# Four attention blocks in one launch: loads, normalisations and GpSimd's work of the first front in another order, statistics behind each output turn, normalised tiles one maximum later

## The chip, the cores and the metric

One core of one Trainium2 chip runs the whole program in one launch. The metric is device time in microseconds (us), the median of three runs. The profile is one further execution, taken by the hardware profiler. Names of engines: PE is TensorE (PEld its weight loads), DVE is VectorE, ACT is ScalarE, POOL is GpSimd, SP is SyncE, which here does nothing but start DMAs (SPq in the rows).

## The reference

The input is x of 16 batches, 512 tokens, 256 features, in fp32. Four residual blocks follow one another, each with 16 heads of 16 features over the 512 tokens of its own batch:

```python
x = x + attn_a(layernorm(x))   # causal, with biases               (stage 0)
x = x + ffn(layernorm(x))      # attention split in two classes     (stage 1)
x = x + attn_b(layernorm(x))   # rotary positions, no causal mask   (stage 2)
x = x + ffn(layernorm(x))      # as stage 1                         (stage 3)
```

In the split block a token's class comes from its similarity to a given vector g (`g_info` in the reference, `guide` in the kernel), scaled by the smallest and largest similarity over all batches. So the stages before (0 and 2) must be done for all batches before the classes of the next stage are known. `layernorm` is (x - mean) / sqrt(var + eps) without weights.

## The kernel before

**Stages and bodies.** The program walks the four stages; in each it runs a body for each of the 16 batches. A body has 16 slots. In a slot PE computes for one head, which runs six ahead (`AHEAD`), four tiles of scores (queries by keys) into two small PSUM tiles (`scores`, L1233), and DVE takes the negated maximum of each row (`maximum`, L899). In the same slot PE computes the transposed scores of heads whose maxima are known (`scores_t`, L1264), ACT the exponential (L1100), and PE the product with the values of an earlier slot's heads (`output_sums`, L1285). The maximum of tile t must be done before PE may write tile t + 2, since there are two `scores` tiles.

**Turns.** Everything else that PE does for a batch shares one PSUM tile, `turn_ps`, and is written out by hand as turns in slots (`TURNS_FIRST`, `TURNS_LATER`): `out` is the output projection (PE L1362, DVE adds it to the residual at L972), `nx` the transposition of the normalised rows for the next stage (PE L1291, ACT copies), `nq` and `nv` its projections (L1315, L1322), `sh` the transposition of the maxima (L1333), `sim` and `simt` the similarities. PE takes a turn at place 0 of a slot behind the score tiles 0 and 1 of the slot, at place 1 behind tile 3. A turn waits for its input and for the turn before it to be read out. All engines run their instructions in program order.

**The front.** What makes a batch ready for a stage is called its front: load x (`load_x`, SP L579), `statistics` (DVE: four `bn_stats`, L849, and four aggregations, L856), `deviation` (POOL: L719 adds eps, L721 raises to -0.5, result `rstd`), `normalise` (DVE: four tiles of `xn`, L867), two transpositions, projections to k, q and v, then `prepare` (POOL L751, L753, L755: three large subtractions that split k or q into three bf16 parts), a store of the parts to DRAM and a load of them in the stacked layout (`load_stacks`, SP L585 and L592, 36 DMAs for a batch). In the causal stage a batch's own front (`OWN`) runs 2 or 3 batches ahead. The front for the next stage (`NXT`) runs in the body after the batch's own, on its residual `x_res`: the tables `NXT_STATS_AT` and `NXT_NORMALISE_AT` name the slot and tile of the maximum behind which DVE does each piece. There it normalises behind the four maxima of slot 8, and the turn `nx` 0 stands at place 0 of slot 9. 46 bodies have such a piece: 15 in stage 0, 15 in stage 1, 16 in stage 2. For the last batch of stages 0 and 2 it is done in `finish`, after the body, as `layer_norm`. At the beginning nothing is running yet: `first` does the fronts of batches 0 and 1, and PE's first score tile waits for all 36 stack loads.

**The order of the beginning.** SP issues the load of x for batch 0, six early loads (weights of k, q, v, biases), 24 more constants, then x for batch 1 (it waits until `xn` of batch 0 is made, since there is one tile `x_new`). DVE does the layer norms of batches 0 and 1, two small steps on vector g (`guide_products`, L834, L836), waits there for POOL's power of it (L789), multiplies (L839), takes the v turns of batch 0, then the layer norm of batch 2. POOL does `deviation` of 0 and 1, g's power, `prepare` k and q of batch 0, `deviation` of 2, `prepare` of batch 1.

What decides the order inside a body are these few lines of DVE's stream:

```python
if m:
    maximum(B + m[0], m[1], t)
...
normal(slot, t)          # statistics or normalise, as the tables say
```

and PE's wait at the turn:

```python
if k in ("xt", "nx"):
    pe.wait_ge(xn_done.sem, xn_done.after(B, FRONT_OF[k]))
```

## Time and profile before

| | |
|---|---|
| median of three runs | 4611.26 us (4603.99, 4611.26, 4611.65) |
| the profiled execution's own time | 4602.96 us |
| its span | 4601.2 us |
| mean granted TensorE clock | 0.976 of full |
| PE busy | 4315.3 us, 94% |
| DVE busy | 3146.4 us, 68% |
| ACT busy | 2501.0 us, 54% |
| POOL busy | 1656.6 us, 36% |
| first score tile of PE starts at | 73.34 us |

Busy is the union of an engine's instructions in the span. The profiled execution's time is its span and what lies around it, 1.8 us. "Waits" in the rows are idle times of an engine with the event that ended them. A later instruction on the same engine can start before the one before it has ended, so the distance from start to start counts, not the duration alone.

### The profile page before, as it was taken

How to read it: one execution, taken by the hardware profiler on the slowest of the kernel's cores; microseconds unless marked ns; L12 is line 12 of the kernel's file. 1: busy time of each engine (PE TensorE's matmuls, PEld its weight loads, DVE VectorE, ACT ScalarE, POOL GpSimd, SP SyncE). 2: the span in 40 equal slices, each digit the busy share in tenths (PEclk: the TensorE clock that was granted, in tenths of full speed). 3: DMA queues.
4: the chain of work that ended last, by engine and by line, in shares of the span. 5: the costliest groups of instructions: out<-in, count | busy, mean ns of one | idle time of the engine just before them, and what ended most of it. 6: DMA issues, size and time to landing. Idle time of an engine off the chain costs nothing.

```text
span 4601.2 us, 70665 instructions
## 1 busy us (share of the span) xinstructions
PE 4315.3 (94%) x26116; PEld 1911.4 (42%) x26116; DVE 3146.4 (68%) x6572; ACT 2501.0 (54%) x3362; POOL 1656.6 (36%) x922
## 2 busy tenths in 40 slices
PE   5999999999789999999999999999999699999999
PEld 2555555555324333343433334334333233333333
DVE  3665656656277777777777767767776388888886
ACT  2555555555345555555555566566666266666665
POOL 3356565564414443535353343343343300000000
PEclk8999999999889999999999999999999799999999
DMA  6454454554332434243433433433433233333331
GB/s 156 137 171 143 147 175 139 170 144 128 103 95 79 135 91 123 86 123 100 110 111 99 134 113 106 128 112 106 128 113 106 87 85 94 94 94 90 89 93 34
DMA packets 302610, 525.56 MB, mean 114 GB/s; under 512 B 58360, under 2 KB 236476, under 8 KB 285884
## 3 DMA queue, kind: packets, MB, share of 16 engines
q1 hardware_dynamic: 259772, 485.39, 36.5%
q10 hardware_dynamic: 42496, 35.66, 2.4%
q8 instruction: 209, 3.42, 0.3%
q14 instruction: 133, 1.09, 0.1%
HBM read 317.30 MB, written 201.46 MB: 113 GB/s over the span
## 4 chain that ended last, share of the span: by engine, by line
PE 77%; DVE 16%; issue 3%; POOL 1%; ACT 1%; DMA 1%; SPq 1%; POOLq 0%; DVEq 0%
PE o_ps L1285 18%; PE scores L1233 17%; DVE neg_max L899 11%; PE scores_t L1264 11%; PE turn_ps L1315 10%; PE turn_ps L1291 6%; PE turn_ps L1362 5%; PE turn_ps L1322 5%; PE turn_ps L1327 1%; DVE xn L867 1%; PE scores L1236 1%; PE scores_t L1267 1%; PE turn_ps L1333 1%; DVE shift_parts L911 1%; DVE shift_parts L909 1%
## 5 line engine op out<-in xcount | busy, mean ns | idle before, releaser
L899 DVE TENSOR_REDUCE neg_max<-scores 128x1 f32<-128x512 f32 (+3 forms) x4096 | 2457.9, 634 | 1098.8 <-PE scores L1233 671.6
L1100 ACT ACTIVATE probs<-scores_t 128x1024 f32<-128x1024 f32 (+2 forms) x2048 | 1850.9, 943 | 1117.9 <-PE scores_t L1264 879.1
L1233 PE MATMUL scores<-k_stack,q_stack 98*128 98x512 bf16 (+4 forms) x4096 | 1296.6, 370 | 122.2 <-DVE neg_max L899 51.8
L1264 PE MATMUL scores_t<-q_stack,k_stack 100*128 100x512 bf16 (+3 forms) x4096 | 1029.4, 362 | 4.0 <-DMA q_stack<-shift_rows 3.4
L1285 PE MATMUL o_ps<-probs,values 128*32 128x512 f32 (+1 forms) x8192 | 1014.3, 566 | 0.1
L1233 PEld LDWEIGHTS scores<-k_stack,q_stack 96*128 96x128 bf16 (+1 forms) x4096 | 362.0, 97 | 1341.0 <-DVE neg_max L899 1072.4
L1264 PEld LDWEIGHTS scores_t<-q_stack,k_stack 100*128 100x128 bf16 x4096 | 393.8, 98 | 443.9 <-issue 120.8
L751 POOL TENSOR_TENSOR parts<-qk_f,parts 128x1024 bf16<-128x1024 f32 x128 | 272.9, 2132 | 477.6 <-ACT parts L1145 455.0
L771 POOL TENSOR_TENSOR sim_inv<-sim_parts,minus_half 128x64 f32<-128x64 f32 x32 | 337.6, 10551 | 195.5 <-DVE sim_parts L981 195.5
L764 POOL TENSOR_TENSOR x_res<-x_res,o_bias_s 128x1024 f32<-128x1024 f32 x32 | 75.7, 2365 | 918.5 <-DMA x_res<-x_after 918.5
L719 POOL TENSOR_SCALAR var_eps<-mean_var 128x4 f32<-128x4 f32 x64 | 14.6, 228 | 993.7 <-DVE mean_var L856 993.7
L1141 ACT ACTIVATE qk_f<-turn_ps 128x512 f32<-128x512 f32 x192 | 114.6, 597 | 327.9 <-PE turn_ps L1315 327.8
L755 POOL TENSOR_TENSOR parts<-rest,parts 128x1024 bf16<-128x1024 f32 x128 | 273.8, 2139 | 10.0
L753 POOL TENSOR_TENSOR rest<-qk_f,parts 128x1024 f32<-128x1024 f32 x128 | 272.7, 2130 | 10.0
L1285 PEld LDWEIGHTS o_ps<-probs,values 128*32 128x32 f32 x8192 | 166.8, 108 | 201.7 <-issue 130.8
L1236 PE MATMUL scores<-causal_qk,ident_b 128*128 128x128 bf16 x1024 | 215.8, 221 | 0.0
L1267 PE MATMUL scores_t<-causal_kq,ident_b 128*128 128x128 bf16 x1024 | 192.3, 220 | 0.0
L739 POOL TENSOR_TENSOR rest<-qk_f,sin_t 128x1024 f32<-128x1024 f32 x32 | 75.3, 2354 | 267.9 <-ACT qk_f L1141 265.6
L1153 ACT COPY v_stage<-turn_ps 128x256 f32<-128x256 f32 x192 | 62.1, 375 | 200.5 <-PE turn_ps L1322 200.5
L1107 ACT COPY out_sums<-o_ps 128x512 f32<-128x512 f32 x256 | 151.1, 590 | 33.9 <-PE o_ps L1285 33.9
L1291 PE MATMUL turn_ps<-ident,out_sums 128*128 128x128 f32 x1024 | 156.4, 275 | 2.9 <-ACT out_sums L1107 2.1
L972 DVE TENSOR_TENSOR x_res<-turn_ps,x_res 128x512 f32<-128x512 f32 x128 | 88.5, 691 | 82.1 <-PE turn_ps L1362 82.1
(113 smaller groups left out, 4112.6 us busy)
## 6 DMA issues: line engine op xcount, KB each, us to landing
q_stack<-q_parts SPq DMA_DIRECT2D x1536, 64.0 KB, 2.6
values<-v_stage SPq DMA_DIRECT2D x64, 1024.0 KB, 4.0
values<-values SPq DMA_DIRECT2D x64, 1024.0 KB, 6.1
k_parts<-parts SPq DMA_DIRECT2D x192, 256.0 KB, 2.8
q_parts<-parts SPq DMA_DIRECT2D x192, 256.0 KB, 4.3
k_stack<-k_parts SPq DMA_DIRECT2D x256, 192.0 KB, 3.2
k_stack<-k_parts SPq DMA_DIRECT2D x256, 128.0 KB, 3.2
x_after<-x_res ACTq DMA_DIRECT2D x48, 512.0 KB, 2.9
```

What stands on the lines that cost most here:

```text
L751: last = nc.gpsimd.tensor_tensor(middle, x, high, ALU.subtract)
L753: last = nc.gpsimd.tensor_tensor(rest[:, :, :], x, high, ALU.subtract)
L755: last = nc.gpsimd.tensor_tensor(low, rest[:, :, :], middle, ALU.subtract)
L771: nc.gpsimd.tensor_tensor(sim_inv[:, :], sim_parts[:, 1, :], minus_half[:, :], ALU.pow).then_inc(sim_pow.sem, 1)
L899: nc.vector.tensor_reduce(neg_max[:, h % G, t:t + 1], bank[:, 0:n], AX.X, ALU.max, negate=True).then_inc(max_done.sem, 1)
L1100: nc.scalar.activation(probs[c][:, h % G, 0:n], st[i][:, 0:n], ACT.Exp).then_inc(exp_done.sem, 1)
L1233: last = nc.tensor.matmul(bank[:, 0:n], q[0:r, h, t * P:(t + 1) * P], k[0:r, h, 0:n], start=True, stop=kind != CAUSAL)
L1236: last = nc.tensor.matmul(bank[:, t * P:(t + 1) * P], ident_b[:, :], causal_qk[:, :], start=False, stop=True)
L1264: last = nc.tensor.matmul(st[i][:, off:off + L - q0], k[0:ROWS, h, kt * P:(kt + 1) * P], q[0:ROWS, h, q0:L], start=True, stop=kind != CAUSAL)
L1285: last = nc.tensor.matmul(o_ps[VW * h:VW * (h + 1), q0:L], values[B.n % 2][:, kt, G * g + h, :], probs[kt // 2][:, h, off:off + L - q0], s ...
L1291: last = nc.tensor.transpose(turn_ps[:, t * P:(t + 1) * P], tile(t), ident[:, :])
L1315: last = nc.tensor.matmul(turn_ps[:, :], weight[:, kt, m * P:(m + 1) * P], xn_t[:, kt, :], start=kt == 0, stop=kt == KT - 1)
```

## The change

It does five things.

1. SP loads x of batch 1 directly behind the early loads and ahead of the 24 constants.
2. POOL does `prepare` of k of batch 0 before `deviation` of batch 1, then `prepare` of q, then `deviation` of batch 2, then batch 1's two `prepare`s, and only then g's power.
3. DVE leaves vector g until behind the layer norm of batch 2, and its last multiplication until behind the first 24 maxima.
4. `NXT_NORMALISE_AT` moves each of the four tiles of `xn` by one maximum: behind tiles 1, 2, 3 of slot 8 and tile 0 of slot 9.
5. In `finish` DVE takes the statistics of tiles 0 and 1 behind the first output turn and those of 2 and 3 behind the second.

Nothing is added or left out. The instruction counts are the same.

```diff
--- before.py
+++ after.py
@@ -106,7 +106,7 @@
 
 
 NXT_STATS_AT = {(6, 0): 0, (6, 2): 1, (7, 0): 2, (7, 1): 3, (7, 2): T}
-NXT_NORMALISE_AT = {(8, t): t for t in range(T)}
+NXT_NORMALISE_AT = {(8, 1): 0, (8, 2): 1, (8, 3): 2, (9, 0): 3}
 X_STATS_AT = {(9, 0): 0, (9, 1): 1, (9, 2): 2, (9, 3): 3, (10, 0): T}
 X_NORMALISE_AT = {(11, t): t for t in range(T)}
 EXTRA_AT = 1
@@ -652,7 +652,6 @@
 
             def first(B):
                 if B.s == 0:
-                    load_x(B + 1)
                     for side in "kq":
                         store_parts(B, OWN, side)
                     store_values(B, OWN)
@@ -701,6 +700,7 @@
             load_x(Batch(0, 0))
             for dst, src in early:
                 sp.dma_start(dst, src).then_inc(early_in, 16)
+            load_x(Batch(0, 1))
             for dst, src in loads:
                 sp.dma_start(dst, src).then_inc(consts_in, 16)
             run(sp, first, body, finish)
@@ -783,16 +783,16 @@
             def first(B):
                 if B.s == 0:
                     deviation(B, OWN)
+                    prepare(B, OWN, "k")
                     deviation(B + 1, OWN)
+                    prepare(B, OWN, "q")
+                    deviation(B + 2, OWN)
+                    for side in "kq":
+                        prepare(B + 1, OWN, side)
                     rest_in(pool)
                     pool.wait_ge(g_step, 2)
                     nc.gpsimd.tensor_tensor(guide_norms[:, 0, :], guide_norms[:, 1, :], minus_half[:, 0:H],
                                             ALU.pow).then_inc(g_step, 1)
-                    for side in "kq":
-                        prepare(B, OWN, side)
-                    deviation(B + 2, OWN)
-                    for side in "kq":
-                        prepare(B + 1, OWN, side)
                 else:
                     pool.wait_ge(c_ext, class_count(B))
                     nc.gpsimd.partition_all_reduce(all_extremes[:, :], extremes[:, :], P,
@@ -830,11 +830,13 @@
             for i in range(2):
                 nc.vector.memset(qx[i][0:PARTS, :, :, :], 0.0).then_inc(preset, 1)
             nc.vector.memset(sim_rows[:, :], 0.0).then_inc(preset, 1)
-            def guide_products():
+            def guide_squares():
                 nc.vector.tensor_tensor(guide_square, guide, guide, ALU.mult).then_inc(g_step, 1)
                 dve.wait_ge(g_step, 1)
                 nc.vector.tensor_reduce(guide_norms[:, 1, :], guide_square.rearrange("p (h c) -> p h c", h=H),
                                         AX.X, ALU.add).then_inc(g_step, 1)
+
+            def guide_weights():
                 dve.wait_ge(g_step, 3)
                 nc.vector.tensor_tensor(guide_sel[:, :, 0:H], guide_sel[:, :, 0:H],
                                         guide_norms[:, 0, :].unsqueeze(1).broadcast_to([P, KT, H]), ALU.mult).then_inc(g_step, 1)
@@ -1024,12 +1026,15 @@
             def first(B):
                 if B.s == 0:
                     layer_norm(B, OWN)
-                    layer_norm(B + 1, OWN)
-                    rest_in(dve)
-                    guide_products()
+                    for piece in range(T + 1):
+                        statistics(B + 1, OWN, piece)
+                    for t in range(T):
+                        normalise(B + 1, OWN, t)
                     take_turn(B, "v", 0)
                     take_turn(B, "v", 1)
                     layer_norm(B + 2, OWN)
+                    rest_in(dve)
+                    guide_squares()
                 else:
                     find_classes(B)
                 for h in range(AHEAD):
@@ -1041,6 +1046,8 @@
                         shift(B, 0)
                     if h == G:
                         take_turn(B, "sh", 0)
+                if B.s == 0:
+                    guide_weights()
                 register_queries(B)
 
             def body(B):
@@ -1080,8 +1087,14 @@
                 for k, i in finish_turns(B.s):
                     if k in DVE_TURNS:
                         take_turn(B, k, i)
-                    if (k, i) == ("out", 1) and has_next(B.s):
-                        layer_norm(B, NXT)
+                    if has_next(B.s) and (k, i) == ("out", 0):
+                        for piece in (0, 1):
+                            statistics(B, NXT, piece)
+                    if has_next(B.s) and (k, i) == ("out", 1):
+                        for piece in range(2, T + 1):
+                            statistics(B, NXT, piece)
+                        for t in range(T):
+                            normalise(B, NXT, t)
 
             run(dve, first, body, finish)
```

DVE's stream in stage 2, from the aggregation of a batch's statistics on (`neg_max<-scores` are the maxima, slots 7, 8 and 9; `xn` the normalised tiles). Before:

```order
L856 BN_AGGR mean_var<-bn 128x2 x4
L899 TENSOR_REDUCE neg_max<-scores1 128x1
L899 TENSOR_REDUCE neg_max<-scores0 128x1
L867 TENSOR_SCALAR xn<-x_res,mean_var,rstd 128x256
L899 TENSOR_REDUCE neg_max<-scores1 128x1
L867 TENSOR_SCALAR xn<-x_res,mean_var,rstd 128x256
L899 TENSOR_REDUCE neg_max<-scores0 128x1
L867 TENSOR_SCALAR xn<-x_res,mean_var,rstd 128x256
L899 TENSOR_REDUCE neg_max<-scores1 128x1
L867 TENSOR_SCALAR xn<-x_res,mean_var,rstd 128x256
L899 TENSOR_REDUCE neg_max<-scores0 128x1
```

The maxima are tile 3 of slot 7, tiles 0 to 3 of slot 8 and tile 0 of slot 9. With the change:

```order
L858 BN_AGGR mean_var<-bn 128x2 x4
L901 TENSOR_REDUCE neg_max<-scores1 128x1
L901 TENSOR_REDUCE neg_max<-scores0 128x1
L901 TENSOR_REDUCE neg_max<-scores1 128x1
L869 TENSOR_SCALAR xn<-x_res,mean_var,rstd 128x256
L901 TENSOR_REDUCE neg_max<-scores0 128x1
L869 TENSOR_SCALAR xn<-x_res,mean_var,rstd 128x256
L901 TENSOR_REDUCE neg_max<-scores1 128x1
L869 TENSOR_SCALAR xn<-x_res,mean_var,rstd 128x256
L901 TENSOR_REDUCE neg_max<-scores0 128x1
L869 TENSOR_SCALAR xn<-x_res,mean_var,rstd 128x256
L901 TENSOR_REDUCE neg_max<-scores1 128x1
```

The last `xn` now stands behind the maximum of tile 0 of slot 9. PE's stream is the same in both: the turn `nx` 0 stands behind the score tiles 0 and 1 of slot 9.

DVE's beginning, before (`att` holds vector g there):

```order
L867 TENSOR_SCALAR xn<-x_new,mean_var,rstd 128x256 x4
L834 TENSOR_TENSOR att<-att 128x256
L836 TENSOR_REDUCE guide_norms<-att 128x16
L839 TENSOR_TENSOR guide_sel<-guide_sel,guide_norms 128x2x16
L939 TENSOR_TENSOR v_stage<-turn_ps,v_bias 128x16x16 x4
```

The first row is batch 1's. With the change, from the same row on:

```order
L869 TENSOR_SCALAR xn<-x_new,mean_var,rstd 128x256 x4
L941 TENSOR_TENSOR v_stage<-turn_ps,v_bias 128x16x16 x4
L851 BN_STATS bn<-x_new 128x6 x4
L858 BN_AGGR mean_var<-bn 128x2 x4
L869 TENSOR_SCALAR xn<-x_new,mean_var,rstd 128x256 x4
L834 TENSOR_TENSOR att<-att 128x256
```

Vector g's three steps have left the place between `xn` of batch 1 and the v turns of batch 0.

POOL's beginning with the change, from batch 0's deviation on:

```order
L719 TENSOR_SCALAR var_eps<-mean_var 128x4
L721 TENSOR_TENSOR rstd<-var_eps,minus_half 128x4
L751 TENSOR_TENSOR parts<-qk_f,parts 128x2x512
L753 TENSOR_TENSOR rest<-qk_f,parts 128x1024
L755 TENSOR_TENSOR parts<-rest,parts 128x2x512
L719 TENSOR_SCALAR var_eps<-mean_var 128x4
L721 TENSOR_TENSOR rstd<-var_eps,minus_half 128x4
L751 TENSOR_TENSOR parts<-qk_f,parts 128x2x512
```

Before, both deviations and g's power (L789) stood ahead of the first L751. Now batch 1's deviation stands between k and q of batch 0.


## Rows read from the trace of the kernel before

**Rows 1.** The chain that ended last, by engine, from the page.

```profile
PE 77%; DVE 16%; issue 3%; POOL 1%; ACT 1%; DMA 1%; SPq 1%; POOLq 0%; DVEq 0%
```

**Rows 2.** Timeline of the first front: start us, us, engine, line, op, tiles, [idle before].

```profile
25.76 1.41 DVE L849 BATCH_NORM_STATS2 bn<-x_new 128x6 f32<-128x256 f32 x4 [12.22 <-DMA x_new<-x]
...
26.45 0.62 ACT L1145 CAST parts<-qk_f 128x512 bf16<-128x512 f32 x1
...
34.28 2.12 POOL L751 TENSOR_TENSOR parts<-qk_f,parts 128x1024 bf16<-128x1024 f32 x1
...
36.38 0.74 DVE L939 TENSOR_TENSOR v_stage<-turn_ps,v_bias 128x256 f32<-128x256 f32 x2
...
47.51 1.41 SPq L635 DMA_DIRECT2D q_parts<-parts  x3
...
48.96 0.51 SPq L640 DMA_DIRECT2D values<-v_stage  x1
...
51.26 1.96 SPq L585 DMA_DIRECT2D k_stack<-k_parts  x3
...
60.35 6.92 DVE L867 TENSOR_SCALAR xn<-x_new,mean_var,rstd 128x256 f32<-128x256 f32 x4 [1.47 <-POOL rstd L721]
...
73.34 0.27 PE L1233 MATMUL scores<-k_stack,q_stack 96*128 96x128 bf16 x1 [21.25 <-DMA q_stack<-q_parts]
```

**Rows 3.** Timeline, second batch of stage 2, slots 8 and 9.

```profile
2641.06 1.04 POOL L721 TENSOR_TENSOR rstd<-var_eps,minus_half 128x4 f32<-128x4 f32 x1
...
2642.13 0.41 DVE L867 TENSOR_SCALAR xn<-x_res,mean_var,rstd 128x256 f32<-128x256 f32 x1 [0.30 <-POOL rstd L721]
...
2642.61 0.39 PE L1233 MATMUL scores<-k_stack,q_stack 96*128 96x512 bf16 x1
...
2643.06 0.40 DVE L867 TENSOR_SCALAR xn<-x_res,mean_var,rstd 128x256 f32<-128x256 f32 x1
...
2643.38 0.68 DVE L899 TENSOR_REDUCE neg_max<-scores 128x1 f32<-128x512 f32 x1
...
2643.99 0.40 DVE L867 TENSOR_SCALAR xn<-x_res,mean_var,rstd 128x256 f32<-128x256 f32 x1
...
2645.36 0.66 PE L1291 MATMUL turn_ps<-ident,xn 128*128 128x128 f32 x4
...
2647.37 1.29 DVE L899 TENSOR_REDUCE neg_max<-scores 128x1 f32<-128x512 f32 x2 [0.87 <-PE scores L1233]
```

**Rows 4.** The same slots: a batch of stage 0, then one of stage 1.

```profile
337.45 0.22 PE L1236 MATMUL scores<-causal_qk,ident_b 128*128 128x128 bf16 x1
...
337.83 0.55 DVE L899 TENSOR_REDUCE neg_max<-scores 128x1 f32<-128x384 f32 x1
...
339.54 0.28 DVE L899 TENSOR_REDUCE neg_max<-scores 128x1 f32<-128x128 f32 x1
...
339.68 0.66 PE L1291 MATMUL turn_ps<-ident,xn 128*128 128x128 f32 x4
...
1464.23 0.39 PE L1233 MATMUL scores<-k_stack,q_stack 98*128 98x512 bf16 x1
...
1466.95 0.66 PE L1291 MATMUL turn_ps<-ident,xn 128*128 128x128 f32 x4
```

**Rows 5.** Line L867: its instructions on `x_res`, and what its engine waited for.

```profile
L867 DVE TENSOR_SCALAR xn<-x_res,mean_var,rstd x192: 399/403/415, 193.3 to 3588.6; 128x256 f32<-128x256 f32 x192
...
  POOL rstd L721: 13.3, 22
```

**Rows 6.** Timeline of PE, the two output turns at stage 0's end.

```profile
1214.91 3.57 PE L1362 MATMUL turn_ps<-wo_causal,att_t 128*128 128x256 f32 x8 [0.68 <-ACT att_t L1157]
...
1219.26 1.99 PE L1362 MATMUL turn_ps<-wo_causal,att_t 128*128 128x256 f32 x8 [0.78 <-DVE x_res L972]
```

**Rows 7.** Stage 1: a wait of PE; then windows (PE, PEld, DVE, ACT, POOL busy, PEclk, DMA).

```profile
1418.25 0.23 PE L1333 MATMUL turn_ps<-ident_b,shift_parts 128*32 128x128 bf16 x1 [1.51 <-DVE shift_parts L911]
...
1416.00:1426.00 10.00, 8.40 (x40) 4.45 (x38) 6.30 (x12) 4.15 (x6) 9.62 (x5) 0.83 0.36 132
```

## The prediction

> **What bounds the kernel now.** I read the page's chain that ended last first: PE holds 77% of it and DVE 16% [rows 1]. So PE's stream sets the time, and wherever DVE is late with something that PE waits for, that lateness is added to it. Then I read the timeline where the change acts: the first 74 us, slots 8 and 9 of a body in each stage, and the end of stage 0.
>
> In the front the reader is to see a serial chain. Batch 1's x lands late, behind the constants (DVE idles 12.22 us for it at 25.76), POOL's `prepare` of k, whose input was complete at 26.45 + 0.62 = 27.07, starts only at 34.28, the parts of q are stored at 47.51, the stacks are loaded from 51.26 on, and PE starts at 73.34 [rows 2]. In slots 8 and 9 the reader is to see PE and DVE in lock step: DVE alternates a maximum and an `xn` tile, and PE's turn `nx` starts as soon as the fourth tile is done (the third starts at 2643.99, the fourth 0.92 later and takes 0.40, so it ends at 2645.31; `nx` starts at 2645.36) [rows 3]. There is no slack in that handover.
>
> **The tiles of `xn`, one maximum later.** It has two sides. In stage 2 DVE waits 0.30 us for `rstd` before the first tile [rows 3], in all 22 such waits are 13.3 us, the openings and ends of stages included [rows 5]. With a maximum more in front, those in bodies go. But the fourth tile now stands behind the maximum of tile 0 of slot 9, while PE's turn `nx` stands where it stood. PE will wait for one more maximum than now.
>
> Worked out for stage 2 [rows 3]. From start to start a maximum of 512 takes 2643.99 - 2643.38 = 0.61 and an `xn` tile 2643.38 - 2643.06 = 0.32. PE's tile 2 of slot 8 starts at 2642.61, held by the products before it, which the change doesn't touch. Its result is there after 0.39 and DVE takes it 0.05 later: 2643.05. Then DVE must do maximum 2, `xn` 1, maximum 3, `xn` 2, maximum 0 of slot 9: 3 x 0.61 + 2 x 0.32 = 2.47, then `xn` 3, 0.40, and PE starts 0.05 later: 2645.97 against 2645.36. The delay is 0.6 us, and the wait for `rstd` that is saved lies in it already. The same for stage 1, where no wait for `rstd` stands: 1464.23 + 0.44 + 2.47 + 0.45 = 1467.59 against 1466.95, again 0.6 [rows 4]. In stage 0 the maxima are of 384, 512 and 128 columns. Each is about 0.08 shorter from start to start than its duration: 0.47, 0.61 and 0.20 [rows 3, 4]. From the end of the mask matmul, 337.67, plus 0.05: 337.72 + 0.47 + 0.61 + 0.20 + 0.64 + 0.45 = 340.09 against 339.68, so 0.4 [rows 4]. The last two bodies of stage 0 have no x to normalise and wait for `rstd` longest; there loss and gain cancel by the same sum, and I take 0.
>
> Does the body give it back? DVE idles 0.87 us for PE soon behind `nx` [rows 3]. So DVE has no arrears there that PE's delay could hide: what follows is started by PE and moves with it, and ACT and POOL are fed by the same turns. I count it in full. `xn<-x_res` has 192 instructions [rows 5], 48 groups of four, 46 of them in bodies. The sum: 16 in stage 2 and 15 in stage 1 by 0.6 are 18.6, and 13 in stage 0 by 0.4 are 5.2, together **+23.8 us**. Bounds: 0.4 everywhere gives 18, 0.7 gives 30. Below nothing it can't go unless the fourth tile is not what PE waits for.
>
> **The first front.** POOL's k now starts at 27.1. Six operations of `prepare` took 47.51 - 34.28 = 13.2 with what lies between, so k is done at 33.7. Then `deviation` of batch 1, 1.4 us like elsewhere (its power alone is 1.04 [rows 3]): 35.1. Then q until 41.7, which is 5.8 earlier than now. That is not what PE gets. DVE's `xn` of batch 1 becomes ready at the very moment POOL starts q. The row for that situation is the one at 60.35: four tiles beside three such POOL operations took 6.92, where a tile alone is 0.40 [rows 2, 5]. So `xn` of batch 1 ends at 42.1, and the v turns of batch 0, queued behind it on DVE, start there instead of at 36.38 [rows 2]. The steps on vector g, which stood in that place, are gone, but a larger block has come. Between the two v turns PE has eight matmuls of 256 columns, after 6 us of idleness; the same shape took 3.57 us after small gaps with the clock at its lower level (1.2 GHz) and 1.99 at the upper [rows 6], and I take 3.57. Then: 42.1 + 0.8 + 3.6 + 0.8 = 47.3, the values' store issues there instead of at 48.96, the load of x behind it, and the stacks from 48.6 on instead of 51.26, since q's parts have landed by then. That is 2.7 earlier. SP's 36 issues and the queues stay as long as they are, with slightly more backlog. I take **-2.5 us**. Bounds: -1 if the transfers are the bound, -4.3 if PE's clock stays up, -6 if the tiles of `xn` aren't held by POOL.
>
> The constants now come 10 us later: SP reaches them after `xn` of batch 0 at about 14 and has them issued by 26, before it has k's parts to store. Nothing needs them before PE's first score tile and g's steps. POOL's power for g falls behind `prepare` of q of batch 1, some microseconds before DVE has finished the 24 maxima, and PE waits at that place for a DMA of the maxima anyway. I cost these at nothing. If that cover is gone, it is the power's few microseconds, once.
>
> **Statistics behind each output turn.** Two of four `bn_stats` move under PE's second output turn, which is 1.99 long [rows 6]. The four take 1.41 [rows 2], so two ends of a stage save 0.65 each: **-1.3 us**. Chances that something else is late there are small, POOL's `deviation` comes next.
>
> **The sum.** +23.8 - 2.5 - 1.3 = **+20.0 us**, against 4602.96 of the profiled execution: 4623.0. The median shown stands 8.3 higher, at 4611.26; of the four executions two are near 4603.5 and two near 4611.5. I predict the median from their middle, 4607.5 + 20 = 4627.5, some 0.35 to 0.43% slower. A measurement of this kernel can tell about 0.2%, 9 us, from no change.
>
> **TensorE's clock** could move it further. In stage 1 PE waited 1.51 us for DVE at 1418.25, and in the 10 us around it the granted clock was 0.83, between its two levels of 2.4 and 1.2 GHz [rows 7]. So gaps of that size precede a fall here, and a fall costs some 1.6 us, the difference between the two rows of output turns [rows 6]. The new gap before `nx` is 0.9 us, in 31 bodies of stages 1 and 2. I think it too short, but it comes on top of others. In a sentence of its own: the Trainium skill (TensorE: Matmul & The Clock Gate, "Why this matters for your kernels") ties such falls to longer idle gaps between bursts of matmuls than any in these rows. The trace does not agree with it, since the clock fell beside a gap of 1.51 us [rows 7]; by that page the new gap would cost nothing beyond itself and the sum would stay at +20.
>
> **Rivals.**
> 1. *The gain is real and the wait isn't* (faster). Place: the turn `nx`. If PE's delay were taken up in the rest of each body, what is left is -2.5 - 1.3, and if in addition the removed waits for `rstd` count (15 bodies of stage 2 by 0.30 [rows 3], 4.5 us) and the front gives its 6 us, it is -11.8: 4599 from the profiled time's side, -0.26%. It decides from the point at which DVE, not PE, sets the pace behind `nx`. For: DVE is in arrears up to there. Against: its 0.87 us of idleness right behind. 8%.
> 2. *Nearly nothing*: half or more of the wait is absorbed, +12 - 4, or the delay per body is 0.2. 4613 to 4616. 9%.
> 3. *The clock falls at the new gap* in many bodies: 31 x 1.6 would add 50 us: up to 4675. Against: the new gap is little over half of the one that preceded a fall [rows 7]. 7%.
> 4. *The front becomes worse*: g's power or the late `xn` of batch 1 delays the start by 5 us. 4635. It is inside the range of the forecast and takes 5%.
>
> My forecast has the remaining 71%. The lower end of the range takes in rival 2 and the bounds of 18 and -6 with fewer falls of the clock in stage 1 (the new length of a body changes how they fall), 4609. The upper end takes in 30 and some more falls, 4648. Faster by over 0.2%: 0.08. Within 0.2%: 0.12. Slower: 0.80.
>
> **What would show it.** In the profile after: PE's `nx` matmuls with an idle time of about 0.9 us behind "DVE xn", some 44 times, where they have almost none now; no waits of DVE for `rstd` in bodies, while batch 1's grows to some 15 us (statistics ready at about 19, `rstd` at 35); batches of stage 2 that follow one another 0.6 us later than now; the four `xn` of batch 1 taking about 7 us from 35 on; PE's first score tile at 70 to 72. The prediction is wrong if the batches of stage 2 are no longer than before, or if PE's start moves by more than 6 us.

## The result, and the profile after

The change makes the kernel slower by half a per cent: 4636.47 us median of seven runs (4623.59 to 4637.31) against 4611.26 of the kernel before, also seven runs (4588.40 to 4617.01) beside them. The ratio is 1.0055, 95% interval 1.0037 to 1.0073, which is 17 to 34 us. The forecast was 4627.5, range 4609 to 4648.

| | before | after |
|---|---|---|
| the profiled execution's own time | 4602.96 us | 4626.76 us |
| its span | 4601.2 us | 4624.9 us |
| mean granted TensorE clock | 0.976 | 0.975 |
| PE busy | 4315.3 us | 4317.6 us, 93% |
| DVE busy | 3146.4 us | 3144.5 us, 68% |
| ACT busy | 2501.0 us | 2501.7 us, 54% |
| POOL busy | 1656.6 us | 1657.7 us, 36% |
| first score tile of PE | 73.34 us | 72.01 us |

No engine has noticeably more work: PE's busy time grows by 2.3 us, and the other 21.4 of the 23.7 us of span are idle time of PE. The chain's shares point at DVE, which has 17% in place of 16% [rows 1].

```profile
PE 77%; DVE 17%; issue 3%; DMA 1%; ACT 1%; POOL 1%; SPq 0%; DVEq 0%; POOLq 0%; ACTq 0%
```

**Slots 8 and 9.** The timeline of the second batch of stage 2 of the changed kernel, first DVE, then PE, answers to [rows 3].

```profile
2652.79 0.40 DVE L869 TENSOR_SCALAR xn<-x_res,mean_var,rstd 128x256 f32<-128x256 f32 x1
2653.48 0.69 DVE L901 TENSOR_REDUCE neg_max<-scores 128x1 f32<-128x512 f32 x1 [0.29 <-PE scores L1246]
2654.08 0.40 DVE L869 TENSOR_SCALAR xn<-x_res,mean_var,rstd 128x256 f32<-128x256 f32 x1
2654.40 0.68 DVE L901 TENSOR_REDUCE neg_max<-scores 128x1 f32<-128x512 f32 x1
2655.01 0.40 DVE L869 TENSOR_SCALAR xn<-x_res,mean_var,rstd 128x256 f32<-128x256 f32 x1
2655.32 0.68 DVE L901 TENSOR_REDUCE neg_max<-scores 128x1 f32<-128x512 f32 x1
2655.93 0.40 DVE L869 TENSOR_SCALAR xn<-x_res,mean_var,rstd 128x256 f32<-128x256 f32 x1
2656.24 0.68 DVE L901 TENSOR_REDUCE neg_max<-scores 128x1 f32<-128x512 f32 x1
2658.39 1.29 DVE L901 TENSOR_REDUCE neg_max<-scores 128x1 f32<-128x512 f32 x2 [1.47 <-PE scores L1246]
```

```profile
2655.14 0.39 PE L1246 MATMUL scores<-k_stack,q_stack 96*128 96x512 bf16 x1 [0.41 <-DVE neg_max L901]
2656.38 0.66 PE L1304 MATMUL turn_ps<-ident,xn 128*128 128x128 f32 x4 [0.85 <-DVE xn L869]
```

The reader is to see three things. The wait for `rstd` before the first tile is gone, but DVE now waits 0.29 us for PE's score tile before the next maximum, at 2653.48: it gets no further ahead than that tile, which PE's products hold. The maximum at 2655.32 stands between the third and the fourth tile and pushes the fourth, whose end (2655.93 + 0.40) releases `nx` at 2656.38, 0.85 us after PE had nothing else to do. And behind `nx` DVE waits longer for PE, 1.47 instead of 0.87, so the delay is not made up there. The body grows by less than 0.85 because PE's waits before it, 0.20 us at 2643.20 and 0.37 in the row below in the kernel before, are now one of 0.41.

```profile
2645.04 0.39 PE L1233 MATMUL scores<-k_stack,q_stack 96*128 96x512 bf16 x1 [0.37 <-DVE neg_max L899]
```

In stage 0 the same gap is 0.50:

```profile
339.63 0.65 PE L1304 MATMUL turn_ps<-ident,xn 128*128 128x128 f32 x4 [0.50 <-DVE xn L869]
```

Over the whole program, the answer on line L869 (which waits its engine had, and who waited for it) against [rows 5]: DVE's waits for `rstd` fall from 22 to 5, but their sum rises, because batch 1 now waits for it at the beginning; and 49 times PE waits for `xn`, 57.2 us together. In the kernel before, PE's own waits for it were 3, together 24.5 us, those at the beginning and at the ends of stages.

```profile
L869 DVE TENSOR_SCALAR xn<-x_res,mean_var,rstd x192: 400/403/413, 191.9 to 3608.2; 128x256 f32<-128x256 f32 x192
...
  POOL rstd L721: 21.4, 5
...
  PE turn_ps L1304: 57.2, 49
```

**The bodies.** From the first `xn` tile of one batch to that of the next is the length of a body. In stage 2 three in a row of the changed kernel:

```profile
2583.15 0.40 DVE L869 TENSOR_SCALAR xn<-x_res,mean_var,rstd 128x256 f32<-128x256 f32 x1
...
2652.79 0.40 DVE L869 TENSOR_SCALAR xn<-x_res,mean_var,rstd 128x256 f32<-128x256 f32 x1
...
2722.42 0.40 DVE L869 TENSOR_SCALAR xn<-x_res,mean_var,rstd 128x256 f32<-128x256 f32 x1
```

69.64 and 69.63, against 2711.19 - 2642.13 = 69.06 before. From such rows the 23.7 us can be laid out by stretch, each worked out as the difference of two starts:

| stretch | before | after | difference |
|---|---|---|---|
| start to the first `xn` of a body | 193.26 | 191.89 | -1.4 |
| stage 0, to the `xn` of its last batch | 1031.99 | 1038.80 | +6.8 |
| from there to the first `xn` of stage 1 | 163.54 | 160.55 | -3.0 |
| 15 batches, stage 1 | 1114.71 | 1121.75 | +7.0 |
| 15 batches, stage 2 | 1036.34 | 1045.23 | +8.9 |
| the last batch of stage 2, with its end | 47.78 | 49.04 | +1.3 |
| the rest, mostly stage 3 | 1013.58 | 1017.64 | +4.1 |

The stretch with -3.0 holds a wait of 2.19 us for the maxima that the kernel before had at 1320.46 and the changed one not. In stage 1 a body in which PE's clock stays up is 72.66 before and 73.28 after, again 0.6; a body with one or two falls of the clock is some 2 to 4 us longer. Besides the low stretch at its opening, the clock's records show 12 falls in stage 1 before and 13 after, every one behind a wait of 1.4 to 2.2 us at the turn `sh`. The last row holds a wait of 2.17 us in stage 3 and the one fall of the clock behind it, which the kernel before did not have at this place (timeline of PE; eight products with the values take 1.93 there, where with the clock up they take 1.06):

```profile
3702.91 0.29 PE L1346 MATMUL turn_ps<-ident_b,shift_parts 128*32 128x128 bf16 x1 [2.17 <-DVE shift_parts L913]
3703.01 1.93 PE L1298 MATMUL o_ps<-probs,values 128*32 128x512 f32 x8
```

**The front.** The timeline of the first 73 us of the changed kernel answers to [rows 2].

```profile
17.78 1.40 DVE L851 BATCH_NORM_STATS2 bn<-x_new 128x6 f32<-128x256 f32 x4 [4.34 <-DMA x_new<-x]
...
27.06 2.12 POOL L751 TENSOR_TENSOR parts<-qk_f,parts 128x1024 bf16<-128x1024 f32 x1 [15.04 <-ACT parts L1158]
...
33.87 1.04 POOL L721 TENSOR_TENSOR rstd<-var_eps,minus_half 128x4 f32<-128x4 f32 x1
...
34.88 2.12 POOL L751 TENSOR_TENSOR parts<-qk_f,parts 128x1024 bf16<-128x1024 f32 x1
34.95 6.93 DVE L869 TENSOR_SCALAR xn<-x_new,mean_var,rstd 128x256 f32<-128x256 f32 x4 [15.29 <-POOL rstd L721]
41.43 1.41 SPq L635 DMA_DIRECT2D q_parts<-parts  x3
41.80 0.74 DVE L941 TENSOR_TENSOR v_stage<-turn_ps,v_bias 128x256 f32<-128x256 f32 x2
...
42.59 3.78 PE L1335 MATMUL turn_ps<-wv_causal,xn_t 128*128 128x256 f32 x8 [6.90 <-DVE v_stage L941]
46.41 0.76 DVE L941 TENSOR_TENSOR v_stage<-turn_ps,v_bias 128x256 f32<-128x256 f32 x2 [3.87 <-PE turn_ps L1335]
...
48.11 2.46 SPq L585 DMA_DIRECT2D k_stack<-k_parts  x3
...
72.01 0.26 PE L1246 MATMUL scores<-k_stack,q_stack 96*128 96x128 bf16 x1 [14.80 <-DMA q_stack<-q_parts]
```

`prepare` of k starts 7.2 us earlier than before and q's parts are stored 6.1 earlier. The stacks start only 3.1 earlier, since `values` waits for the v turns, and those for `xn` of batch 1, 6.93 us beside POOL's subtractions. PE starts 1.3 earlier. Vector g's steps, now behind the first maxima, cost nothing: the first `xn` of a body comes 119.9 us behind PE's first score tile in both kernels (193.26 - 73.34 and 191.89 - 72.01).

**The ends of stages.** Timeline at the end of stage 2: two `bn_stats` now lie under the second output turn, and PE's idle time before `nx` is 4.91, before it was 5.43.

```profile
3601.77 0.75 DVE L851 BATCH_NORM_STATS2 bn<-x_res 128x6 f32<-128x256 f32 x2
...
3604.55 0.75 DVE L851 BATCH_NORM_STATS2 bn<-x_res 128x6 f32<-128x256 f32 x2
...
3608.70 1.11 PE L1304 MATMUL turn_ps<-ident,xn 128*128 128x128 f32 x4 [4.91 <-DVE xn L869]
```

### The profile page after: what moved, and what is told of

Read it like the earlier page. It is cut to its first block, busy times and chain, and to the rows that moved or that the text cites. A ratio compares the mean times of both kernels' runs of the same rounds, so it can differ in the third digit from the quotient of the medians.

```text
span 4624.9 us, 70665 instructions
## 1 busy us (share of the span) xinstructions
PE 4317.6 (93%) x26116; PEld 1913.8 (41%) x26116; DVE 3144.5 (68%) x6572; ACT 2501.7 (54%) x3362; POOL 1657.7 (36%) x922
## 4 chain that ended last, share of the span: by engine, by line
PE 77%; DVE 17%; issue 3%; DMA 1%; ACT 1%; POOL 1%; SPq 0%; DVEq 0%; POOLq 0%; ACTq 0%
PE o_ps L1298 18%; PE scores L1246 17%; DVE neg_max L901 11%; PE scores_t L1277 11%; PE turn_ps L1328 10%; PE turn_ps L1304 6%; PE turn_ps L1375 5%; PE turn_ps L1335 5%; DVE xn L869 1%; PE turn_ps L1340 1%; PE scores L1249 1%; PE scores_t L1280 1%; PE turn_ps L1346 1%; DVE shift_parts L911 1%; DVE bn L851 1%
## 5 line engine op out<-in xcount | busy, mean ns | idle before, releaser
L751 POOL TENSOR_TENSOR parts<-qk_f,parts 128x1024 bf16<-128x1024 f32 x128 | 273.1, 2134 | 499.3 <-ACT parts L1158 476.7
L1139 ACT COPY xn_t<-turn_ps 128x512 f32<-128x512 f32 x128 | 75.5, 590 | 140.1 <-PE turn_ps L1304 140.1
```

The costliest lines, as they stand in the source:

```text
L751: last = nc.gpsimd.tensor_tensor(middle, x, high, ALU.subtract)
```

## The experiments

The theory: the loss is the maximum that now stands before the fourth tile, and the rest of the change gives a few microseconds. The rivals: the loss comes from the new front or from the clock, or PE's wait is no loss but only a place where idleness shows. Ten kernels were run, each beside runs of the kernel before.

### The two halves

**The table alone, in the kernel before.**

```diff
-NXT_NORMALISE_AT = {(8, t): t for t in range(T)}
+NXT_NORMALISE_AT = {(8, 1): 0, (8, 2): 1, (8, 3): 2, (9, 0): 3}
```

> The kernel before with the new table of normalised tiles alone. Wait theory (PE waits at the turn nx for the fourth tile, which has one more maximum in front): +24 us against before, 4635 where before is 4611, batches of stage 2 every 69.6 us instead of 69.05, stage 0 every 72.2 instead of 71.8. Clock theory (the new gap makes TensorE's clock fall more often): more than +30, with more stretches of stage 1 at the lower clock. If the loss comes from the redrawn front instead: within 5 us of before.

Measured: 4625.96 against 4604.29, ratio 1.0049 (1.0034 to 1.0064): +15.7 to +29.5 us. PE's waits between 2550 and 3560 us (us in total, times, longest):

```profile
PE turn_ps L1291 <- DVE xn L867: 11.9, 14, 0.9
```

It is the same 11.9 us in 14 waits as in the changed kernel over the same stretch. A body of stage 2 takes 69.64 to 69.66 in most cases, one of stage 0 72.24 in the mean. The table alone makes the whole loss, within the intervals.

**All but the table: the changed kernel with the old table.**

```diff
-NXT_NORMALISE_AT = {(8, 1): 0, (8, 2): 1, (8, 3): 2, (9, 0): 3}
+NXT_NORMALISE_AT = {(8, t): t for t in range(T)}
```

> The changed kernel with the table of before. Wait theory: 24 us less than the changed kernel, so 1 to 4 us under before (the front gives 1.3 by PE's start, the two ends of stages 1.3). If the front costs later what it gives at PE's start: at or above before.

Measured: 4599.34 against 4604.29, ratio 0.9991 (0.9979 to 1.0003): between 9.7 us less and 1.4 more. Bodies of stages 0 and 2 take 71.84 and 69.07, as in the kernel before, and PE starts at 71.28, 2.1 earlier. The predicted -3.8 lies in the middle of that interval; that it is a gain isn't shown by the median, only by the trace.

### Is it the place of `nx`, or the number of maxima before the fourth tile?

**The turn `nx` 0 behind the eight products with the values**, so that it comes when its input is there (the changed kernel, new table):

```diff
-                    turns(0)
+                    late = any(k == "nx" for k, _, _ in turns_of(B.s, B.n, slot, 0))
+                    if not late:
+                        turns(0)
...
+                    if late:
+                        turns(0)
```

> The changed kernel with PE's turn nx 0 behind the slot's eight products with the values instead of ahead of them. Wait theory: the products (about 1 us) fill the 0.85 us that PE waited, so the 24 us go, and as DVE now also hands over its maxima earlier, 0.3 us in each of 31 bodies more: 10 to 16 us under before, 4595 to 4601 where before is 4611. If PE's wait was not what cost the time: no change against the changed kernel.

Measured: 4613.31 against 4604.29, ratio 1.0021 (1.0009 to 1.0033). **The expectation was missed.** The wait of `nx` is gone, and PE is 0.4 us per body of stage 2 faster than in the changed kernel, but the kernel doesn't fall below the one before. A body of stage 2 takes 69.22, of stage 0 72.12. The timeline of PE in the second batch of stage 2 shows what took the wait's place:

```profile
2656.61 0.39 PE L1246 MATMUL scores<-k_stack,q_stack 96*128 96x512 bf16 x1 [0.41 <-DVE neg_max L901]
2656.93 1.06 PE L1298 MATMUL o_ps<-probs,values 128*32 128x512 f32 x8
2657.93 0.66 PE L1304 MATMUL turn_ps<-ident,xn 128*128 128x128 f32 x4
2658.42 0.60 PE L1246 MATMUL scores<-k_stack,q_stack 96*128 96x512 bf16 x2
2659.35 0.63 PE L1304 MATMUL turn_ps<-ident,xn 128*128 128x128 f32 x4 [0.33 <-ACT xn_t L1139]
```

The second turn `nx` stands behind the next two score tiles, and needs the one turn tile that ACT is still copying out: 0.33 us, 15 times. With 0.41 before the last score tile that is 0.74, where the kernel before waits 0.20 + 0.37. The difference, 0.17, is what a body has grown by.

**The same edit in the kernel before**, with the old table: nothing is late there that it could help, so it must cost.

> The kernel before with PE's turn nx 0 behind the slot's products with the values. With the fourth tile in time there is no wait to fill: what is left is that ACT's copy of nx 0 comes 1 us later, for which nx 1 waited 0.33 us in the version with the new table. So 0.3 us more in each of 46 bodies: up to 14 us above before. If moving the turn were harmless: within 3 us of before.

Measured: 4627.77 against 4602.86, ratio 1.0063 (1.0039 to 1.0087). The same new wait stands in the stretch from 2550 to 3560 us:

```profile
PE turn_ps L1291 <- ACT xn_t L1126: 5.0, 15, 0.3
```

A body of stage 2 takes 69.56, 0.5 more than before; in stage 0 it is 0.2 (72.02 against 71.81). **The size was missed:** up to 14 us was expected, and the interval begins at 18. The expectation priced the wait by its idle time of 0.33. From start to start it costs 0.49: from the pair of score tiles to the second `nx` it is 0.93 here (2654.31 to 2655.24) and was 0.44 (2646.95 to 2647.39), since the two used to overlap. Over the whole slot, from the last score tile before the first `nx` to the transposed scores behind the second, it is 3.20 against 2.79; the last 0.1 of a body is open. This execution also has 15 falls of the clock in stage 1, against 12 of the kernel before. So a turn's place has two neighbours: moving it away from a late input moves it towards the turn behind it.

**Two maxima later instead of one** (the changed kernel):

```diff
-NXT_NORMALISE_AT = {(8, 1): 0, (8, 2): 1, (8, 3): 2, (9, 0): 3}
+NXT_NORMALISE_AT = {(8, 2): 0, (8, 3): 1, (9, 0): 2, (9, 1): 3}
```

> The changed kernel with the tiles of xn yet another maximum later (slots 8 tile 2 to slot 9 tile 1). Wait theory: one more maximum and one more tile of xn in front of the turn, 0.93 us in each of 31 bodies of stages 1 and 2 and up to 1.0 in 13 of stage 0: 43 us above the changed kernel, PE waiting about 1.7 us at nx, unless TensorE's clock then falls there too: in that case over 70 us above it.

Measured: 4710.76 against 4604.29, ratio 1.0240 (1.0218 to 1.0261). That is over 70 us above the changed kernel, where the longer gap alone would make some 41 (31 x 0.92 + 13 x 0.98). The gap before `nx` grew as it should, to 1.77 in stages 1 and 2 and 1.48 in stage 0, by 0.92 and 0.98. The rest is the clock. The timeline of PE, two batches of stage 2:

```profile
2706.87 0.90 PE L1304 MATMUL turn_ps<-ident,xn 128*128 128x128 f32 x4 [1.77 <-DVE xn L869]
2707.70 1.94 PE L1298 MATMUL o_ps<-probs,values 128*32 128x512 f32 x8
...
2922.92 0.66 PE L1304 MATMUL turn_ps<-ident,xn 128*128 128x128 f32 x4 [1.77 <-DVE xn L869]
2923.51 1.07 PE L1298 MATMUL o_ps<-probs,values 128*32 128x512 f32 x8
```

And the windows around them (PE, PEld, DVE, ACT, POOL busy, then the granted clock, DMA share, GB/s):

```profile
2704.00:2710.00 6.00, 3.82 (x17) 0.96 (x16) 2.81 (x7) 2.53 (x4) 0.00 (x0) 0.76 0.25 84
...
2919.00:2925.00 6.00, 3.82 (x23) 1.36 (x21) 3.84 (x9) 2.41 (x3) 0.00 (x0) 1.00 0.10 25
```

Behind the same gap of 1.77 the clock fell from 2.4 to 1.2 GHz in the first case and not in the second. A body with a fall is 72.1 long, one without 70.6. In this kernel the records show 8 falls in stage 0, 23 in stage 1 and 13 in stage 2 from its first `xn` on, in the changed kernel none, 13 and none, in the kernel before none, 12 and none. Of the 44 gaps of 1.48 or 1.77 before `nx`, 28 have a fall beside them: 8 of 13 in stage 0, 7 of 15 in stage 1, 13 of 16 in stage 2. The other falls of stage 1 stand elsewhere, nearly all at the turn `sh`, as in the kernel before. So the gap of 0.85 doesn't bring the clock down here, and one twice as long often does.

**A way to have both: the first three tiles later, the fourth with the third.** It takes the wait for `rstd` away and leaves no maximum of slot 9 before the fourth tile. It is run with the better front of the next section.

```diff
-NXT_NORMALISE_AT = {(8, 1): 0, (8, 2): 1, (8, 3): 2, (9, 0): 3}
+NXT_NORMALISE_AT = {(8, 1): (0,), (8, 2): (1,), (8, 3): (2, 3)}
...
-                            normalise(B + (-1), NXT, NXT_NORMALISE_AT[here])
+                            for tile in NXT_NORMALISE_AT[here]:
+                                normalise(B + (-1), NXT, tile)
```

> The changed kernel with POOL's deviation of batch 1 first, and with tiles 0, 1 and 2 of xn one maximum later as in the change, but tile 3 kept behind the last maximum of slot 8 (two tiles stand there in a row). Last-tile theory (only the maximum in front of the fourth tile costs, since PE's tile 2 of slot 8 starts the run of DVE in any case): nx starts where it did before, batches of stage 2 every 69.05 us, and the time equals the fastest kernel so far (old table, deviation first), 9 to 11 us under before; DVE's waits for rstd are gone and give nothing. If each moved tile costs its part: stage 2 every 69.5 and the time 10 to 15 above before.

Measured: 4596.36 against 4602.86, ratio 0.9995 (0.9982 to 1.0008), so between 8.3 us less and 3.7 more. **The time was missed:** 9 to 11 us less was expected. The bodies of stage 2 came out as expected. Timeline, second batch of stage 2, DVE and then PE:

```profile
2632.51 0.69 DVE L901 TENSOR_REDUCE neg_max<-scores 128x1 f32<-128x512 f32 x1 [0.29 <-PE scores L1247]
...
2634.03 0.73 DVE L869 TENSOR_SCALAR xn<-x_res,mean_var,rstd 128x256 f32<-128x256 f32 x2
2634.68 1.28 DVE L901 TENSOR_REDUCE neg_max<-scores 128x1 f32<-128x512 f32 x2
```

```profile
2632.08 0.60 PE L1247 MATMUL scores<-k_stack,q_stack 96*128 96x512 bf16 x2
...
2634.18 0.39 PE L1247 MATMUL scores<-k_stack,q_stack 96*128 96x512 bf16 x1 [0.41 <-DVE neg_max L901]
2634.82 0.66 PE L1305 MATMUL turn_ps<-ident,xn 128*128 128x128 f32 x4 [0.26 <-DVE xn L869]
```

The gap before `nx` shrinks from 0.85 to 0.26, by 0.59, one maximum from start to start. The body takes 69.05, exactly the kernel before. So in stage 2 the loss is the one maximum before the fourth tile, and the first three tiles come out even.

They come out even because two things cancel. Count from the end of PE's score tile 2 of slot 8, which the tables don't move. In the kernel before, DVE takes it 0.38 late (2643.38 against 2642.61 + 0.39), here 0.04 late (2632.51 against 2632.08 + 0.39), which gives 0.34. But behind it DVE now has one tile of `xn` more, which takes 0.32. Where DVE was less late, the sum is a loss, and stage 0 shows it: there DVE was only 0.16 late (337.83 against 337.67), and a body takes 72.02 against 71.81, with a gap of 0.30 before `nx`. So half of stage 0's loss comes from moving the first three tiles. That is some 3 of the missing microseconds; the rest of them isn't explained.

### The front

Four kernels ask what holds its gain back. One run's front must be read with care. POOL's k waits for PE's projections, and in the same front it starts at 24.64, 25.52 or 26.51 (the three kernels with `deviation` first), according to how early TensorE's clock rises: four matmuls of 512 columns take 3.78 us before it does and 1.98 after. And the stretch from the first stack load to PE's start is 21.5, 22.1 and 23.1 us in three traces with the front of before. So differences of 1 us, and for k of 2, say nothing. Times of starts in us:

| | load of x(1) first, alone | changed | v turns before `xn` of batch 1 | deviation before k | the same, old table |
|---|---|---|---|---|---|
| POOL's k (L751) | 36.22 | 27.06 | 25.43 | 26.51 | 24.64 |
| `xn` of batch 1, duration | 21.26, 1.38 | 34.95, 6.93 | 35.82, 4.77 | 20.42, 1.38 | 20.32, 1.38 |
| v turns | 38.31, 42.92 | 41.80, 46.41 | 32.30, 35.15 | 35.13, 37.97 | 31.52, 34.36 |
| q's parts stored | 49.45 | 41.43 | 39.82 | 40.33 | 37.87 |
| stack loads | 53.20 | 48.11 | 43.57 | 44.09 | 41.63 |
| PE's first score tile | 76.36 | 72.01 | 66.14 | 66.79 | 65.40 |

**The early load alone, in the kernel before.**

```diff
                 if B.s == 0:
-                    load_x(B + 1)
...
             for dst, src in early:
                 sp.dma_start(dst, src).then_inc(early_in, 16)
+            load_x(Batch(0, 1))
```

> The kernel before with only the load of x of batch 1 ahead of the constants. POOL's k still waits behind the power for vector g, and that for the constants, which land 10 us later now. If they land by 28, PE starts at 71 (2 us earlier than before); if they land after 30, PE starts no earlier than before, and the move of the load needs the move of the power.

One run: 4609.81, no difference that one run can tell. PE starts 3.0 later than before: `xn` of batch 1 is done early, but DVE's and POOL's steps on g stand before the v turns and `prepare`, and they wait for the constants that the load was put in front of. Timeline of POOL:

```profile
33.35 2.90 POOL L789 TENSOR_TENSOR guide_norms<-guide_norms,minus_half 128x16 f32<-128x16 f32 x1 [12.13 <-DVE guide_norms L836]
36.22 2.12 POOL L751 TENSOR_TENSOR parts<-qk_f,parts 128x1024 bf16<-128x1024 f32 x1
```

So the load pays only together with g's steps moved out of the way.

**POOL's `deviation` of batch 1 ahead of `prepare` of k** (the changed kernel, new table):

```diff
                     deviation(B, OWN)
+                    deviation(B + 1, OWN)
                     prepare(B, OWN, "k")
-                    deviation(B + 1, OWN)
```

> The changed kernel, new table kept, with POOL's deviation of batch 1 first. Held-tiles theory: PE starts at 68.5 to 69, 3 us less than the changed kernel. Wait theory: that leaves the 24 us of the turn nx, so 20 us above before. If the front mattered more than the turn, it would come to within 5 us of before.

Measured: 4621.78 against 4605.73, ratio 1.0040 (1.0024 to 1.0056). The timeline of DVE: the four tiles of `xn` now run while POOL waits for ACT, and take

```profile
20.42 1.38 DVE L869 TENSOR_SCALAR xn<-x_new,mean_var,rstd 128x256 f32<-128x256 f32 x4 [1.47 <-POOL rstd L721]
```

instead of 6.93. The `deviation` costs POOL nothing, since it was idle there for 15.04 us (the wait in the row at 27.06). PE starts 5.2 us earlier than in the changed kernel, some 2 more than expected; k started 0.5 earlier, and the stretch from the stack loads on was 1.2 shorter, both within what one front varies by.

**DVE takes the v turns ahead of `xn` of batch 1** (the changed kernel, POOL's order as changed):

```diff
+                    take_turn(B, "v", 0)
+                    take_turn(B, "v", 1)
                     for t in range(T):
                         normalise(B + 1, OWN, t)
-                    take_turn(B, "v", 0)
-                    take_turn(B, "v", 1)
```

> The changed kernel with DVE taking batch 0's two v turns ahead of the tiles of xn of batch 1. Held-tiles theory: the v turns at 35.8 and 38.4, PE keeps its upper clock between them, stack loads from 45.2 on, PE starts at about 69. Backlog theory: 71 to 72.

One run: 4631.41, within the spread of the changed kernel's runs. PE starts at 66.14, nearly 3 earlier than expected (k started 1.6 earlier than in the changed kernel, by the clock), but stage 1 had 17 falls of the clock in this execution where the changed kernel had 13. The start is what it shows, not the total. `xn` beside POOL takes 4.77 here and stands behind nothing that PE waits for, so its length doesn't matter.

**The best of both: old table, `deviation` first, all else as changed.**

> The changed kernel with the old table of tiles, and POOL doing deviation of batch 1 ahead of both halves of prepare of batch 0 (x of batch 1 lands at 17.8, so its statistics are there long before k's projection at 27.0). Held-tiles theory (xn of batch 1, caught beside POOL's q, holds back the v turns and so SP's stack loads): xn of batch 1 takes 1.4 us at about 21, the v turns start at 35.8, stack loads start at 44.7 when q's parts have landed instead of at 48.1, PE starts at 68.5 to 69 instead of 72.0. Time 8 to 9 us under before, the fastest so far. Backlog theory (the transfers alone set PE's start, whatever the stores do): PE starts at 71 to 72.

Measured: 4594.58 against 4605.73, ratio 0.9976 (0.9960 to 0.9992), between 3 and 18 us faster: the only kernel here whose whole interval lies below the kernel before. Timeline of PE:

```profile
65.40 0.27 PE L1246 MATMUL scores<-k_stack,q_stack 96*128 96x128 bf16 x1 [21.30 <-DMA q_stack<-q_parts]
```

PE starts 7.9 us earlier than before, and bodies of stages 0 and 2 take 71.82 and 69.07, as before. With the shorter ends of stages (about 1) that makes 9 us; 11 were measured. PE's start was expected at 68.5 to 69. Some 2 us of the difference are the clock's, which rose early in this execution, and the order can't be credited with them.

## Why the prediction was right, and where it was off

**The tiles (+23.8).** Right in mechanism and size. Predicted was a delay of 0.6 per body in stages 1 and 2 and 0.4 in stage 0, 44 times, and nothing in the last two bodies of stage 0. Measured: 0.6 in a body of stage 2, 0.6 in one of stage 1 whose clock stays up, 0.4 in stage 0 (72.21 against 71.80 in most bodies), and 61.54 against 61.57 in the last one. Alone the table cost 22 us between medians. The method was to count from the last thing that the change doesn't touch (a score tile) through DVE's stream to the tile that PE waits for, start to start. The argument that nothing is given back, DVE's 0.87 idle behind `nx` [rows 3], held: it became 1.47.

**The first front (-2.5).** The mechanism was right at each step: k at 27.06 (predicted 27.1), `xn` of batch 1 from 34.95 for 6.93 (35 and 7), v turns at 41.8 (42.1) with PE's eight matmuls at the lower clock, 3.78 (3.57), stacks at 48.11 (48.6). The sentence that SP's 36 issues and the queues stay as long as they are didn't hold in this pair of traces: from the first stack load to PE's start it took 22.1 us before and 23.9 here, so PE gained 1.3 of the 3.1 us. But that is about what the stretch varies by without any change to the front. Three traces with the front of before have 21.5, 22.1 and 23.1, three with the changed front and k at about 27 have 22.9, 23.5 and 23.9. PE starts at 72.77, 73.34 and 74.29 in the former and at 70.88, 71.28 and 72.01 in the latter, in the mean 2.1 earlier. So -2.5 is not refuted, and the pair alone doesn't show that the bound of -1 was the better value. In this pair, of the 1.8 us, 0.5 is between the first and the last issue (the first three take 2.46 instead of 1.96), 1.3 between the last issue's end and PE's start. The latter is 3.7 to 6.1 over all traces; what sets it is open.

**The ends of stages (-1.3).** 0.5 each instead of 0.65. Two `bn_stats` are 0.64 shorter than four, as the sum had it, but they start 0.1 later behind the addition to the residual (3604.55 - 3603.83 = 0.72, before 0.61). Against that the clock was down in output turns here in which it had been up before: 3.78 us for the second of stage 0, where the kernel before took 1.99 [rows 6], and 3.41 for the first of stage 2, where with the clock up such a turn takes 1.99. With the 0.6 of that batch's own `nx` this makes the stretch with the end of stage 2 longer and not shorter.

**The clock.** Rival 3 was rightly held to be unlikely for a gap of 0.9, and for the right reason: a gap of 1.77 in the same place did bring falls, 0.85 did not. Its price of 1.6 per fall is close to what bodies of stage 2 with and without one differ by there (72.1 and 70.6); in stage 1 a body with one fall is 2.3 longer (74.94 and 72.66). In stage 3 one wait of 2.17 us and the fall behind it are nearly 4 of the 24 us of this profiled execution.

**The rivals.** Rival 1, that the wait is not real, falls with the table alone. Rival 2, nearly nothing, falls with the interval, whose low end is 17 us. Rival 4 would have needed a later start of PE. The 4599 given for rival 1 is the median of 4611.26 less 11.8, and not the profiled time, from which it would be 4591.

The predicted median was 9 us too low, of which 4 lie in the middle of the runs before that I started from (4607.5, and the seven runs gave 4611.26), and the rest in the front, the ends and the clock; it is within the scatter of either kernel, 14 us from lowest to highest for this one and 29 for the kernel before.

## What to carry to other kernels

Where one engine waits for the last of several pieces, count from the last event that the change doesn't touch to that last piece: moving all of them by one place to remove a small wait before the first costs a whole place at the last. And a wait that goes is a gain only less the work that the move puts in its stead: three tiles moved and the fourth kept took away the wait of 0.30 us, put one tile of 0.32 behind the score tile, and came out even in stage 2 and 0.2 us worse in stage 0. And when an operation is moved out of a chain, look at what it now runs beside: the gain of a front that starts 7 us earlier was spent on four small DVE operations beside POOL, and came back when they ran 15 us sooner.

An idle time is not its own price, either. Where the waiting operation used to overlap the one before it, a wait of 0.33 us cost 0.49 from start to start.

## What was not expected of the hardware

Four DVE `tensor_scalar` of 128x256 took 1.38 us in an idle moment and 6.93 beside POOL's large `tensor_tensor` operations, 4.77 when they came a little later into the same series; in these series POOL's operations kept their 2.12. A single tile lasted up to 2.28, about one such POOL operation. The answer on line L869 shows it as its longest (min, median, max in ns):

```profile
L869 DVE TENSOR_SCALAR xn<-x_new,mean_var,rstd x64: 400/405/2278, 12.1 to 1000.6; 128x256 f32<-128x256 f32 x64
```

In the trace each of the first three tiles lasts about as long as one POOL operation and ends some 0.15 us behind it (37.15, 39.35 and 41.55 against 37.01, 39.20 and 41.41), and the fourth, behind the last POOL operation, takes 0.40. The Trainium skill (SBUF — State Buffer, "Who interferes with whom") says that DVE's `tensor_scalar` can take a pair of ports that it shares with GpSimd, and that whichever of the two comes second is blocked for the other's whole instruction. The longest tile's length agrees: 2.28 against POOL's 2.12. Which of the two came first the trace doesn't settle: the second tile's record starts 0.01 us before POOL's, and it is the tile that lasts longer.

TensorE's clock fell beside 28 of 44 gaps of 1.48 and 1.77 us in one kernel, and stayed up beside the other 16; beside the gaps of 0.85 and 0.50 of the changed table it never fell in four traces with 46 such gaps each. The Trainium skill (TensorE: Matmul & The Clock Gate, "Why this matters for your kernels") ties such falls to longer idle gaps than these. The rows at 2706.87 and 2707.70 don't agree with it. What tells the bodies with a fall from those without can't be told from these runs.

The spread of one kernel's runs, up to 29 us, goes with the clock. Of the 56 runs of the kernel before that stand beside the experiments, the six with a mean granted clock of 0.978 took 4587 to 4596 us and the four with 0.973 took 4608 to 4613. Stage 1 has 10 to 17 falls in the traces of every kernel but the one with two maxima more, so an edit worth less than about 5 us (an estimate from these intervals and spreads) is seen in the trace and not in the median.
